# Attention followed by a routed expert layer: projection, routing and sends of three of four batches placed inside attention

**Trace summary.** How to read it: one execution, slowest core, us unless ns; L and a number is a source line. 1 busy time by engine, 2 the same in 40 slices (tenths; PEclk the granted TensorE clock), 3 DMA queues, 4 the chain that set the end, 5 groups by cost and what they waited for, 6 DMA issues and landing times.

```text
span 1045.8 us, 21222 instructions
## 1 busy us (share of the span) xinstructions
PE 870.6 (83%) x7543; PEld 367.1 (35%) x7543; DVE 854.5 (82%) x1320; ACT 726.6 (69%) x1393; POOL 335.7 (32%) x673
## 2 busy tenths in 40 slices
PE   4669999999999999999999999999533129999970
PEld 3421222222232232232222222222332117888850
DVE  6999999999999999999999999995465315777755
ACT  2735889888888888888898888888311026777740
POOL 4451331021112103113112103104167722666670
PEclk9976999999999999999999999999855558999995
DMA  3341032113113112212212212101011136777726
GB/s 112 128 145 56 22 115 101 38 51 110 48 43 113 52 38 92 67 49 83 74 52 78 68 51 91 64 33 63 1 39 52 51 114 191 237 243 236 240 89 241
DMA packets 56373, 98.51 MB, mean 94 GB/s; under 512 B 12500, under 2 KB 23567, under 8 KB 56272
## 3 DMA queue, kind: packets, MB, share of 16 engines
q1 hardware_dynamic: 51280, 88.71, 25.9%
q0 software_dynamic: 4992, 8.48, 2.3%
HBM read 54.19 MB, written 44.39 MB: 94 GB/s over the span
## 4 chain that ended last, share of the span: by engine, by line
PE 51%; ACT 22%; DVE 10%; issue 7%; POOL 5%; DMA 3%; DVEq 1%; SPq 0%; POOLq 0%; ACTq 0%
ACT probs L764 21%; PE psum L1318 16%; PE psum L1287 15%; PE psum L1467 6%; PE psum L1479 5%; POOL rows_dram L658 4%; DVE nmax L957 4%; PE psum L1275 3%; PE psum L1304 2%; DMA rows_dram<-row_buf,pos 1%; PE psum L1456 1%; POOL y_dram L667 1%; ACT pv_sb L740 1%; PE psum L1489 1%; PE psum L1344 1%
## 5 line engine op out<-in xcount | busy, mean ns | idle before, releaser
L957 DVE TENSOR_REDUCE nmax<-psum 128x1 f32<-128x1024 f32 x512 | 593.4, 1217 | 35.3 <-PE psum L1275 32.1
L764 ACT ACTIVATE probs<-psum 128x512 f32<-128x512 f32 x1024 | 554.3, 594 | 82.9 <-PE psum L1287 77.5
L1275 PE MATMUL psum<-k_stack,q_stack 48*128 48x512 bf16 x1024 | 330.1, 391 | 13.1 <-DVE nmax L957 10.3
L1287 PE MATMUL psum<-q_stack,k_stack 51*128 51x512 bf16 x1024 | 327.2, 385 | 14.4 <-ACT probs L764 6.5
L1318 PE MATMUL psum<-probs,v_stage 128*32 128x256 f32 x4096 | 328.3, 392 | 1.1
L532 POOL CAST nmax_p<-nmax 128x8 bf16<-128x8 f32 x64 | 12.2, 191 | 504.7 <-DVE nmax L957 504.7
L1318 PEld LDWEIGHTS psum<-probs,v_stage 128*32 128x32 f32 x4096 | 81.5, 108 | 200.1 <-ACT probs L764 144.5
L1287 PEld LDWEIGHTS psum<-q_stack,k_stack 51*128 51x128 bf16 x1024 | 70.2, 93 | 226.9 <-ACT probs L764 147.4
L667 POOL DMA_INDIRECT y_dram<-y_rows,unit_to x92 | 98.7, 1072 | 77.7 <-DVE y_rows L1154 55.6
L1136 DVE TENSOR_TENSOR hid_hl<-hid,hid_hl 128x512 fp32r<-128x512 f32 x92 | 63.7, 692 | 42.1 <-ACT hid_hl L810 40.5
L1275 PEld LDWEIGHTS psum<-k_stack,q_stack 48*128 48x128 bf16 x1024 | 66.4, 94 | 35.4 <-DVE nmax L957 25.6
(11 more groups left out here) (176 smaller groups left out, 737.1 us busy)
## 6 DMA issues: line engine op xcount, KB each, us to landing
rows_dram<-no_rows SPq DMA_DIRECT2D x65, 260.0 KB, 2.1
w1u<-w_dram SPq DMA_DIRECT2D x23, 514.0 KB, 4.6
w2u<-w_dram SPq DMA_DIRECT2D x23, 512.5 KB, 5.1
xu<-rows_dram SPq DMA_DIRECT2D x23, 260.0 KB, 2.7
w_dram<-w_parts SPq DMA_DIRECT2D x8, 514.0 KB, 3.9
w_dram<-w_parts SPq DMA_DIRECT2D x8, 512.5 KB, 5.4
w_raw<-in_L_ffn_W SPq DMA_DIRECT2D x16, 256.0 KB, 3.1
y_in<-y_dram SPq DMA_DIRECT2D x8, 512.0 KB, 6.8
```

Of the source, the lines that this page charges most:

```text
L764: nc.scalar.activation(probs[:, kt % RING, half * 512:(half + 1) * 512], st_bank(s, j), ACT.Exp, scale=SCALE).then_inc(exp_done, 1)
L957: nc.vector.tensor_reduce(nmax[:, s, qt:qt + 1], bank(mx_bank((s - AHEAD) % SLOTS, qt), 2), AX.X, ALU.max, negate=True).then_inc(mx_free, 1)
L1275: ins = mm(bank(at + half), q_stack[rows_of(s, 0, ROWS), place(s), qt * P:(qt + 1) * P], k_stack[rows_of(s, 0, ROWS), place(s), half * 512 ...
L1287: mm(st_bank(s, j), k_stack[rows_of(s, 0, KROWS), place(s), kt * P:(kt + 1) * P], q_stack[rows_of(s, 0, KROWS), place(s), half * 512:(half ...
```

**Starting point.**

| what | us |
|---|---|
| median of 3 runs | 1052.32 (1052.18 to 1052.8) |
| the profiled execution's own time | 1047.57 |
| its span in the profile | 1045.8 |
| TensorE busy | 870.6 (83%) |
| VectorE busy | 854.5 (82%) |
| ScalarE busy | 726.6 (69%) |
| GpSimd busy | 335.7 (32%) |

**Task.**

```python
h = _layernorm(x) * (1 + ca) + sa                    # per-batch modulation
x = x + ga * attention(h)                            # 16 heads, softmax over 1024 keys, then Wo
h = _layernorm(x) * (1 + cb) + sb
gates = (h @ gate_w + gate_b) / temperature
weights, indices = jax.lax.top_k(gates, 2)
weights = softmax(weights)
all_out = gelu(h @ W1[e] + b1[e]) @ W2[e] + b2[e]    # for each expert e
x = x + gb * sum(weights * all_out[indices])
```

**Change tried.** For the first three batches everything from the output projection to the sends of rows now happens inside the attention of the batch after. Tables made once (`score_extra`, `max_extra`) say at which head and step an extra use of a PSUM bank falls; every use, of scores or extra, takes the next place of its ring, and one pair of semaphores per ring (ready and read) counts the places. ScalarE copies the extra banks out. VectorE does one small step of the routing after a row maximum, without waiting for its own last instruction until the next step needs it. GpSimd makes the normalised rows of these batches, and it sends four scatters in each of four heads. Routing works on a whole batch of eight tiles at a time, and the places of rows within a tile column are counted by a scan over the tiles, so that two matmuls give the ranks of a batch. The last batch does the same steps after attention. Clearing of the lists is done earlier in attention, three blocks a head, and the first three weight loads of the expert stage are issued ahead of the wait for the last sends.

The diff, cut to its core:

```diff
+        score_extra, max_extra = {}, {}
+        for m in range(1, HEADS):
+            score_extra[m - 1, SHIFT_AT] = ("shift", m)
+        for m in range(HEADS // 2 - 1):
+            max_extra[2 * m + 2, OUT_AT] = ("out", m)
+        for r in range(EARLY):
+            h = H * (r + 1)
+            score_extra[h + 1, 11], score_extra[h + 2, 11] = ("turn", KG * r), ("turn", KG * r + 1)
+            max_extra[h + 2, 2], max_extra[h + 3, 2] = ("project", KG * r), ("project", KG * r + 1)
+            score_extra[h + 6, 11], score_extra[h + 7, 11] = ("columns", KG * r), ("columns", KG * r + 1)
+            score_extra[h + 8, 11], score_extra[h + 11, 2] = ("logits", r), ("ranks", r)
+
+        score_at = {("shift", 0): 0}
+        for n in range(HEADS):
+            for j in range(2 * QT):
+                if (n, j) in score_extra:
+                    score_at[score_extra[n, j]] = len(score_at)
+                score_at["score", n, j] = len(score_at)
...
+        max_at = {}
+        for m in range(AHEAD):
+            for qt in range(QT):
+                max_at["max", m, qt] = len(max_at)
+        for n in range(HEADS):
+            for qt in range(QT):
+                if (n, qt) in max_extra:
+                    max_at[max_extra[n, qt]] = len(max_at)
+                if n + AHEAD < HEADS:
+                    max_at["max", n + AHEAD, qt] = len(max_at)
...
+        def score_bank(*name):
+            return bank(score_at[name] % SBANKS)
+        def scores_read(*name):
+            return SBANKS + score_at[name] + 1
...
+            load_w1(0)
+            load_w2(0)
+            load_w1(1)
+            for r in range(ROW_RING):
+                sp.wait_ge(rows_sent[r], NG // ROW_RING * 2 * GT * 16)
             for step in range(-4, UNITS):
-                for load, u in ((load_x, step + 4), (load_w1, step + 3), (load_w2, step + 2)):
-                    if 0 <= u < UNITS:
+                for load, u, loaded in ((load_x, step + 4, 0), (load_w1, step + 3, 2), (load_w2, step + 2, 1)):
+                    if loaded <= u < UNITS:
                         load(u)
...
+            def rows_made_here(g):
+
+                r, b = g % ROW_RING, g // KG
+                addresses(g)
+                for t in range(GT):
+                    n = g * GT + t
+                    last = nc.gpsimd.tensor_scalar(h2_t[:, t, :], x_sb[:, g, t, :], mean[:, n:n + 1], rstd[:, n:n + 1],
+                                                   ALU.subtract, ALU.mult)
+                link(last)
+                of_batch = [m[:, b:b + 1, :].broadcast_to([P, GT, D]) for m in (scB, shB)]
+                link(nc.gpsimd.tensor_tensor(h2_t[:, :, :], h2_t[:, :, :], of_batch[0], ALU.mult))
+                link(nc.gpsimd.tensor_tensor(row_buf[:, r, 0, :, 0:D], h2_t[:, :, :], of_batch[1], ALU.add))
+                nc.gpsimd.tensor_copy(row_buf[:, r, 1, :, 0:D], row_buf[:, r, 0, :, 0:D]).then_inc(rows_made, 1)
...
+                    pool.wait_ge(rows_made, g + 1)
+                else:
+                    pool.wait_ge(last_rows_copied, g % KG + 1)
+                for t in range(GT):
+                    at = g % KG * GT + t
+                    nc.gpsimd.indirect_dma_start(
+                        rows_dram, bass.IndirectOffsetOnAxis(ap=pos[:, pair % 2, n, at:at + 1], axis=0),
+                        row_buf[:, r, n, t, :], None).then_inc(rows_sent[r], 16)
...
+                if r >= 0:
+                    if h == 0:
+                        for g in (KG * r, KG * r + 1):
+                            stage_out(g)
+                    if h == 4:
+                        rstd_of(2 + r, slice(PT * r, PT * r + PT))
+                        pool.wait_ge(rstd_ready, 3 + r)
+                    if h in (4, 5):
+                        rows_made_here(KG * r + h - 4)
+                    if h == 11:
+                        pool.wait_ge(rows_cleared, (E * N // BLK + 1) * 16)
+                    if 11 <= h <= 14:
+                        send_rows(KG * r + (h - 11) // 2, (h - 11) % 2)
+
+            for g in (NG - 2, NG - 1):
+                stage_out(g)
+            for g in (NG - 2, NG - 1):
+                link(addresses(g))
+            rstd_of(2 + EARLY, slice(PT * EARLY, NT))
+            for g in (NG - 2, NG - 1):
                 for n in range(2):
-                    for t in range(GT):
-                        nc.gpsimd.indirect_dma_start(
-                            rows_dram, bass.IndirectOffsetOnAxis(ap=pos[:, k, n, t:t + 1], axis=0),
-                            row_buf[:, r, n, t, :], None).then_inc(rows_sent[r], 16)
+                    send_rows(g, n)
...
+            for n in range(HEADS):
+                r, h = n // H - 1, n % H
+                        if j == 3 and n % 2 == 0 and n:
+                            evac_pv(n // 2 - 1)
+                        if r >= 0 and h == 10 and j == 2:
+                            exp_gap(r)
+                        if (n, j) in score_extra:
+                            kind, which = score_extra[n, j]
+                            EVAC[kind](which)
+                        act.wait_ge(score_ready, score_at["score", n, j] + 1)
+                        nc.scalar.activation(probs[:, kt % RING, half * 512:(half + 1) * 512],
+                                             score_bank("score", n, j), ACT.Exp, scale=SCALE).then_inc(score_read, 1)
...
+            for g in (NG - 2, NG - 1):
+                evac_turn(g)
+            for g in (NG - 2, NG - 1):
+                evac_columns(g)
+            for g in (NG - 2, NG - 1):
+                nc.scalar.activation(row_buf[:, g % ROW_RING, 1, :, 0:D], row_buf[:, g % ROW_RING, 0, :, 0:D],
+                                     ACT.Copy).then_inc(last_rows_copied, 1)
+            evac_logits(B - 1)
+            exp_gap(B - 1)
+            evac_ranks(B - 1)
...
+            def stats_of(g, tiles):
+
+                dve.wait_ge(max_read, maxima_read("project", g))
+                mark(row_stats(g, tiles))
...
+            def choose(r):
+                settled()
+                mark(nc.vector.tensor_tensor(chosen[:, :, :], hot[:, 0, :, :], hot[:, 1, :, :], ALU.add))
+
+            def count_up(r):
+                settled()
+                mark(nc.vector.tensor_tensor_scan(
+                    prefix[:, :, :].rearrange("p e t -> p (e t)"), not_first[:, :, :].rearrange("p e t -> p (e t)"),
+                    chosen[:, :, :].rearrange("p e t -> p (e t)"), 0.0, ALU.mult, ALU.add))
+
+            def add_counts(r):
+                settled()
+                if r == 0:
+                    ins = nc.vector.tensor_copy(counts[:, 0, :, :], prefix[:, :, :])
+                else:
+                    ins = nc.vector.tensor_tensor(counts[:, r % 2, :, :], prefix[:, :, :],
+                                                  counts[:, 1 - r % 2, :, PT - 1:PT].broadcast_to([P, E, PT]), ALU.add)
+                ins.then_inc(chosen_ready, 1)
...
+            def route(r, h, kt):
+
+                if h in (2, 3) and kt >= GT:
+                    stats_of(KG * r + h - 2, [kt - GT])
+                elif h == 4 and kt == 0:
+                    halves_joined(r)
...
+                elif h == 9 and kt == 4:
+                    top_gap(r)
+                elif h == 9:
+                    top_places(r, range(3 * (kt - 5), min(3 * (kt - 4), PT)))
+                elif h == 10 and kt == 0:
+                    top_numbers(r)
+                elif h == 10 and kt == 1:
+                    one_hot(r)
+                elif h == 10 and kt == 2:
...
+                elif h == 11 and kt == 4:
+                    ranks_based(r)
+                elif h == 11 and kt == 5:
+                    ranks_picked(r)
+                elif h == 11 and kt == 6:
+                    ranks_summed(r)
+                elif h == 11 and kt == 7:
+                    positions(r)
...
+            for n in range(HEADS):
+                for kt in range(QT):
+                    if (n, kt) in max_extra:
+                        kind, which = max_extra[n, kt]
+                        if kind == "out":
+                            out_rows(which)
+                        else:
+                            residual(which)
+                    if n + AHEAD < HEADS:
+                        reduce_max(n + AHEAD, kt)
+                    if n >= H:
+                        route(n // H - 1, n % H, kt)
+            out_rows(HEADS // 2 - 1)
...
+            r = B - 1
+            for g in (NG - 2, NG - 1):
+                residual(g)
+                stats_of(g, range(GT))
+            halves_joined(r)
...
+            for g in (NG - 2, NG - 1):
+                rows_made_here(g)
+            logits_biased(r)
+            logits_scaled(r)
+            top_values(r, range(PT))
...
+            ranks_based(r)
+            ranks_picked(r)
+            ranks_summed(r)
+            positions(r)
...
+            def turn_out(g):
+
+                pe.wait_ge(o_staged, g + 1)
```

(228 more changed lines are left out.)

592 lines of the change are left out of this document (264 added, 328 removed).

**Outcome.** Faster: a run takes 4.5% less time than it did.

The change makes the kernel faster: 1003.86 us (median of 4 runs, 1002.09 to 1008.89) against 1052.25 us, a ratio of 0.9548 with a 95% interval of 0.9518 to 0.9577, or 48.4 us less.

A forecast was written before the change was run, and what follows sets the result against it. The prediction took the stretch between attention and the experts' first layer, with its 64 scatters on GpSimd, to set the end. 1052.3 - 64 (stretch) + 22 (attention) gave about 1010 us, range 998 to 1030.

The forecast's parts named there:

- 64 us gained between attention and the experts: Between last output transpose and first expert matmul: 60 us from scatters plus about 9 from early weights, less about 5.
- 22 us lost in attention: In attention, for three batches: VectorE's inserted steps, about 7 us each, plus the score ring's places, perhaps 3 us each.
- Scatters: After attention, first scatter to last landing: 16 scatters instead of 64, 84 us becomes 24, so 60 us go.
- The last batch's routing ahead of its first scatter: After attention: the last batch's projection and ranking stand whole ahead of its first scatter, which comes about 5 us later.
- Early weight loads: Before the first expert matmul: xuT waits about 9 us for w1; loading weights early saves about 9 us.
- VectorE's steps: In attention: sixteen selections and some 25 steps a batch, nearly added because VectorE is hardly idle, about 7 us.
- the score ring's further places: In attention: extra ring places cost perhaps 3 us a batch on ScalarE and TensorE, partly hidden.
- The other side: In attention: 3 x 40 inserted steps each stall the two rings half a microsecond extra; ends near 1056 us; slower 0.03.
- GpSimd has room: In attention: GpSimd has room for the sends of the three batches moved there; no cost was put on them.

**Why the prediction was right, and the step of it that was not.**

The forecast was 1010 us, 998 to 1030, as the sum of 64 us gained between attention and the experts and 22 us lost in attention; the measured median is 1003.86. The two profiles give 59.4 and 18.8 us for these two terms. Each came near, but the second only because two errors in it nearly cancelled, and that was luck. The spans of these profiles lie 38.7 us apart; the rest of the 48.4 us lies between the profiled executions and the medians and is not broken down.

*The main cause.* The kernel is faster because 48 of 64 scatters, at about 1.26 us each on GpSimd, and the serial routing of six of eight groups both left the stretch between attention and the experts, which fell from 115.1 to 55.7 us, while attention grew by 18.8 us. Neither does it alone. With 48 scatters left out and all routing kept in the stretch, the kernel took 1020.18 us against 1050.69: a gain of 30.5, and GpSimd then waited 39.5 us for VectorE's positions. With the routing moved and all scatters kept in the stretch it took 1046.88 us, a gain of 3.8; by the traces the stretch was 16.2 us shorter there, and attention, which now held the routing, 15.8 us longer. With both moved the gain is 48.4 (against 1052.25). The two ran side by side, with the scatters on top and the routing 30 us beneath. The routing was also rewritten, to work on a batch at a time; no run separates that from its move.

*Scatters: right in size, thin in reason.* The prediction took 60 us off the part from the first scatter to the last landing, by counting GpSimd's scatters; the traces show 84.1 us before and 21.4 after, 62.7 less. Its price of 1.37 us a scatter was a little high, as it held waits for VectorE's positions; one scatter followed another after about 1.26 us. The count held because the routing moved too. Had only the scatters moved, the same sum would have been wrong by 30 us, and nothing in it said so.

*The last batch's routing ahead of its first scatter: right.* It was put 5 us later; it came 5.1 us later (28.2 us after the last output transpose instead of 23.1).

*Early weight loads: wrong.* The prediction took 9 us for them, from the wait between the operand at 853.71 and what it read as the first expert matmul at 863.50. That row is the second unit's; the first unit's matmuls ran at 855.72. The chain of waits had led through the later ones. With the loads put back behind the rows the time was 1003.47 us, and the trace showed 7.7 us instead of 6.1 from the last landing to the first expert matmul: 1.6 us.

*Attention: near the sum, from terms that were off.* The prediction put VectorE's steps at 7 us a batch and the score ring's further places at about 3, partly hidden, 22 us in all, or 7.3 a batch. Attention grew by 18.8 us in the profiled execution and by 15.7 in the one with the loads put back. The groups do show some 7 us of routing on VectorE a batch, but against heads of the same kernel with nothing put in, a batch paid about 10 us more than the kernel before paid there: the term was too small by about 3 us a batch. Two terms were not in the sum at all. Heads with nothing put in became shorter: 19.6 us for two instead of about 20.2, close to 5 us in sixteen heads, of which the first batch, where no routing is inserted, keeps 3.5. The counting of ring places is the likely reason; it was not tested alone. And TensorE's clock fell to half inside attention, which cost 5.8 us in the profiled execution. Without the falls the three batches cost 22.3 - 5.8 = 16.5 us net.

*The other side did not come.* The rival, that every inserted step stalls the two rings by half a microsecond beyond its own time, is not what the trace shows: where the steps are bunched, a maximum follows a selection within 0.1 us, and a batch paid some 3 us beyond VectorE's own 7, not 20. Nor does the 1056 us named for it follow from its own figures, since 60 us on top of 1010 are 1070.

*GpSimd has room: right.* With the scatters inside attention (and the weight loads put back) attention grew by 15.7 us, with the scatters behind it by 15.8, in traces in which the clock fell in the same two heads.

**What to carry to other kernels.**

When a serial stretch has two chains side by side, count both before moving one: the gain of moving the longer ends at the length of the other, here at 30 of 60 us. Work fitted into a loop in which an engine has hardly any idle time costs at least that engine's own busy time, here 7 us on VectorE and about 10 us of the loop a batch, so move it if that is less than what it takes on the path that it leaves. And look up which iteration a row of the chain of waits belongs to, in the engine's timeline, before reading a wait from it.

**What the hardware showed that was not expected.**

TensorE's clock fell to half inside attention, which it did not in the kernel before (granted clock 1.00 from 110 to 735 us). The granted clock stands at 1.00 or 0.50 there, 2.4 or 1.2 GHz, and a value between is the mean of a row. In the kernel after one fall came right after the sixteen router matmuls of 8 columns (their 1.88 us end at 511.15, chain of waits), as the windows show (us, then busy time and count of PE, PEld, DVE, ACT, POOL, granted clock, DMA share, GB/s):

```profile
509.27 1.88 PE psum L1534 x16
```

```profile
508.00:511.00 3.00, 3.00 (x26) 2.51 (x22) 1.31 (x3) 1.07 (x2) 0.00 (x0) 1.00 0.55 180
511.00:512.00 1.00, 1.00 (x14) 0.34 (x15) 0.46 (x1) 0.72 (x2) 0.00 (x0) 1.00 0.00 0
512.00:514.00 2.00, 2.00 (x18) 0.42 (x16) 1.99 (x2) 1.19 (x3) 0.00 (x0) 0.58 0.00 0
514.00:516.00 2.00, 2.00 (x16) 0.34 (x12) 1.23 (x2) 1.09 (x2) 0.00 (x0) 0.57 0.09 25
516.00:518.00 2.00, 2.00 (x26) 0.56 (x24) 1.66 (x3) 1.84 (x4) 0.98 (x5) 1.00 0.08 25
```

The profile shows the engine busy throughout these rows. In the four traces with the routing inside attention, the clock fell behind these router matmuls in six batches of twelve, at a cost of about 1.5 us each, so they do not bring it about every time. The longer fall, from 703 to 713 us, followed heads in which VectorE's selections had stretched each step of the loop, so that TensorE did less in the same time and was busy for only 1.39 of 2.00 us just before the row in which it fell:

```profile
700.00:702.00 2.00, 1.39 (x12) 0.27 (x11) 2.00 (x4) 1.19 (x2) 1.02 (x3) 1.00 0.01 3
702.00:704.00 2.00, 1.66 (x8) 0.72 (x8) 1.88 (x5) 0.68 (x2) 0.00 (x0) 0.87 0.00 0
704.00:706.00 2.00, 2.00 (x13) 0.33 (x12) 1.30 (x2) 0.57 (x2) 0.00 (x0) 0.50 0.03 8
```

It cost 4.35 us; the same steps in the other two batches brought no fall. That these falls are why the runs of this kernel spread over 6.8 us (1002.09 to 1008.89; mean granted clock 0.936 and 0.926) is possible and was not tested; the kernel before with 48 scatters left out spread over 4.2 us, with no such fall in the trace of it. The Trainium skill, "TensorE: Matmul & The Clock Gate", section "What's actually happening", says that the gate follows how busy the array has been recently; the longer fall agrees, as TensorE was busy for 1.39 of 2.00 us ahead of it; ahead of the shorter one the profile shows TensorE busy throughout from 508 us on, with narrow matmuls.

A scatter's 0.96 us on GpSimd is not its transfer: the landing of the last one came 2.30 us after its instruction began, while scatters began about 1.26 us apart. The Trainium skill, "Perfetto Trace Analysis", section "DMA Instruction — SWDGE (GPSIMD)", says that such a row ends when the descriptors are written, not when the data has moved; the trace agrees, with 0.96 us in the row and 2.30 us to the landing.
